# Sixteen gather buffers instead of eight in the expert stage of a transformer layer, and a new order of the last attention tile's jobs

### Which function is being tuned?

```python
def attention(x):                       # H=16, Q_LORA=192, KV_LORA=64, ROPE=NOPE=64, V=128
    q = ((x @ Wqa) @ Wqb) -> heads;  kv = x @ Wkva -> c_kv (64), k_pe (64)
    q_pe, k_pe = rope(q_pe), rope(k_pe)
    k_nope, v = split(c_kv @ Wkvb)
    probs = softmax(causal(q_full @ k_full.T * 128 ** -0.5))
    return (probs @ v) @ Wo

def ffn(x):                             # E=16, I=176, K=2, shared width 352
    scores = softmax(x @ gate_w)
    topk_w, topk_idx = top_k(scores, 2)
    y = sum_k topk_w[k] * (silu(g_e) * u_e) @ w_down[e]     # e = topk_idx[k]
    return y + (silu(g_s) * u_s) @ shared_down

x = x + attention(layernorm(x))
out = x + ffn(layernorm(x))
```

### Which lines change?

There are sixteen gather buffers: eight as before, and eight in the memory of the queries `qT`, which is free after the last scores. Gather n goes to buffer n mod 16 and waits for the send of block n - 16; the result buffers `m_ys` and the semaphores `m_out` stay eight. The unrolled rounds of the gathers, the transposes and the sends are of sixteen blocks now, with pads over two rounds instead of four. On SP, the first gathers are split around the turn of the last output, and the other DMAs of the last two tiles stand between other gathers. On POOL, five sends stand ahead of the last norm instead of one, eleven ahead of the last `picks` instead of nine, fifteen ahead of the last scatter instead of thirteen. Gates, up and down products of the last tile move from after blocks 8, 9 and 12 to after 10, 11 and 14, the second table from 13 to 15 to 15 to 18, and the load of the dense part from block 20 to 22. On DVE, the making of the first table is cut into three pieces, after units 10, 11 and 12 of the last tile instead of all after 11, and `taken_blocks` moves from unit 13 of that tile to after the router of tile NT - 2.

```diff
--- before.py
+++ after.py
@@ -51,7 +51,8 @@
 UPRE = [sum(UNITS[:i]) for i in range(TB)]
 EARLY = 32
 FULL = NMT - E
-PAD_ROUNDS = 4
+XG = 16
+PAD_ROUNDS = 2
 LN_STEPS = 14
 NEWTON = 3
 XS = 2
@@ -261,7 +262,7 @@
         xn_s = [sem(f"xn_made{k}") for k in range(2)]
         scattered = [sem(f"scattered{k}") for k in range(2)]
         stored = [sem(f"stored{k}") for k in range(2)]
-        xg_in = [sem(f"xg_in{k}") for k in range(8)]
+        xg_in = [sem(f"xg_in{k}") for k in range(XG)]
         m_out = [sem(f"m_out{k}") for k in range(8)]
         c_loaded = [sem(f"c_loaded{k}") for k in range(8)]
 
@@ -322,7 +323,12 @@
 
         q_mem = qT[:, :, :, :].rearrange("p t a n -> p (t a n)").bitcast(F32)
         os_mem = pT[:, 1, :, :, :].rearrange("p a g n -> p (a g n)").bitcast(F32)
-        xg, _ = carve(work, 2 * NPE, (XB, ROW), F16)
+        xg_a, _ = carve(work, 2 * NPE, (XB, ROW), F16)
+        xg_b, _ = carve(q_mem, 0, (XB, ROW), F16)
+
+        def xg(k, a, b):
+
+            return (xg_a if k < XB else xg_b)[:, k % XB, a:b]
         pT_mem = pT[:, 0, :, :, :].rearrange("p a g n -> p (a g n)").bitcast(F32)
         xgT, p_at = carve(pT_mem, 0, (2, 2, KD, P), F16)
         m_hs, p_at = carve(pT_mem, p_at, (2, 2, I_E), F16)
@@ -509,13 +515,13 @@
 
             def expert_rows(n, q):
                 row = sp.value_load(tab[0:1, 0, ds(n, 1)], min_val=0, max_val=DUMMY)
-                sp.dma_start(xg[:, q, :], lists[ds(row, P), :]).then_inc(xg_in[q], 16)
+                sp.dma_start(xg(q, 0, ROW), lists[ds(row, P), :]).then_inc(xg_in[q], 16)
 
             def early_rows(first, last):
                 for n in range(first, last):
-                    if n >= XB:
-                        sp.wait_ge(m_out[n % XB], 16 * (n // XB))
-                    expert_rows(n, n % XB)
+                    if n >= XG:
+                        sp.wait_ge(m_out[n % XB], 16 * (n // XB - 1))
+                    expert_rows(n, n % XG)
 
             def write_pad(e):
                 row = sp.value_load(free_i[0:1, ds(e, 1)], min_val=0, max_val=DUMMY - P)
@@ -525,40 +531,44 @@
             for par in range(2):
                 sp.wait_ge(scattered[par], 16 * TOPK * (NT // 2 - 1))
             load_residual(NT - 1)
-            early_rows(0, XB)
+            early_rows(0, 6)
             turn_output(NT - 1, 1)
+            early_rows(6, XB)
+
+            sp.wait_ge(s.s_made, 2 * unit_of(NT - 1, units(NT - 1)))
+            early_rows(XB, 10)
             turn_hidden(NT - 2)
-            early_rows(XB, XB + 1)
+            early_rows(10, 18)
             store_dense(NT - 2)
             turn_x2(NT - 1)
-            early_rows(XB + 1, XB + 6)
-            turn_hidden(NT - 1)
-            early_rows(XB + 6, XB + 10)
-            store_dense(NT - 1)
             sp.wait_ge(s.used_ready, 1)
             sp.dma_start(lists[DUMMY:DUMMY + P, :], pad[:, :]).then_inc(s.pads, 16)
-            early_rows(XB + 10, EARLY)
+            early_rows(18, 21)
+            turn_hidden(NT - 1)
+            early_rows(21, 25)
+            store_dense(NT - 1)
+            early_rows(25, EARLY)
 
             sp.wait_ge(s.tab_ready, 2)
             sp.wait_ge(s.used_ready, 2)
             for par in range(2):
                 sp.wait_ge(scattered[par], 16 * TOPK * NT // 2)
             sp.wait_ge(s.pads, 16)
-            with sp.Fori(EARLY // XB, EARLY // XB + PAD_ROUNDS) as m:
-                for q in range(XB):
-
-                    sp.wait_ge(m_out[q], m * 16)
-                    own_wait(sp)
-                    expert_rows(m * XB + q, q)
+            def later_rows(m, q):
+
+                sp.wait_ge(m_out[q % XB], m * 32 + (16 * (q // XB) - 16))
+                own_wait(sp)
+                expert_rows(m * XG + q, q)
+
+            with sp.Fori(EARLY // XG, EARLY // XG + PAD_ROUNDS) as m:
+                for q in range(XG):
+                    later_rows(m, q)
                     if q % 2:
-                        write_pad((m - EARLY // XB) * (E // PAD_ROUNDS) + q // 2)
+                        write_pad((m - EARLY // XG) * (E // PAD_ROUNDS) + q // 2)
             sp.wait_ge(s.pads, 16 * (E + 1))
-            with sp.Fori(EARLY // XB + PAD_ROUNDS, NMT // XB) as m:
-                for q in range(XB):
-
-                    sp.wait_ge(m_out[q], m * 16)
-                    own_wait(sp)
-                    expert_rows(m * XB + q, q)
+            with sp.Fori(EARLY // XG + PAD_ROUNDS, NMT // XG) as m:
+                for q in range(XG):
+                    later_rows(m, q)
             for q in range(XB):
                 sp.wait_ge(m_out[q], 16 * (NMT // XB))
 
@@ -870,7 +880,7 @@
                 for a in range(2):
                     for k in range(KD):
                         last = pe_.transpose(tt[par][:, (2 * a + k) * P:(2 * a + k + 1) * P],
-                                             xg[:, q, a * D + k * P:a * D + (k + 1) * P], id16[:, :])
+                                             xg(q, a * D + k * P, a * D + (k + 1) * P), id16[:, :])
                 last.then_inc(s.m_xT, 1)
 
             def expert_of(n):
@@ -929,47 +939,47 @@
                     pe_.wait_ge(s.tab_ready, 2)
                     read_expert(n + 3, n + 3 - EARLY)
                     e.append(held_expert(n + 3 - EARLY))
-                xg_transposes(n + 4, (n + 4) % XB, n % 2, (n + 4) // XB)
+                xg_transposes(n + 4, (n + 4) % XG, n % 2, (n + 4) // XG)
                 expert_down(n, n % 2, e[n])
                 if n == 1:
                     out_projection(NT - 1)
                 if n == 2:
                     down(NT - 2)
-                if n == 8:
+                if n == 10:
                     gates(NT - 1)
-                if n == 9:
+                if n == 11:
                     ups(NT - 1)
-                if n == 12:
+                if n == 14:
                     down(NT - 1)
-                if n == 15:
+                if n == 18:
                     turn_table(2, ("down", NT - 1))
 
             nc.disable_value_cache = False
-            with pe_.Fori(EARLY // XB, NMT // XB - 1) as m:
+            with pe_.Fori(EARLY // XG, NMT // XG - 1) as m:
                 e = [held_expert(k) for k in range(3)]
-                for q in range(XB):
-                    n = m * XB + q
+                for q in range(XG):
+                    n = m * XG + q
                     h_transposes(n, q % 2)
                     expert_up(n + 2, q % 2, e[q + 2])
-                    if q + 3 < XB:
+                    if q + 3 < XG:
                         e.append(expert_of(n + 3))
                     else:
 
-                        read_expert(n + 3, q + 3 - XB)
-                        e.append(held_expert(q + 3 - XB))
-                    xg_transposes(n + 4, (q + 4) % XB, q % 2, m + (q + 4) // XB)
+                        read_expert(n + 3, q + 3 - XG)
+                        e.append(held_expert(q + 3 - XG))
+                    xg_transposes(n + 4, (q + 4) % XG, q % 2, m + (q + 4) // XG)
                     expert_down(n, q % 2, e[q])
             nc.disable_value_cache = True
             e = [held_expert(k) for k in range(3)]
-            for q in range(XB):
-                n = NMT - XB + q
+            for q in range(XG):
+                n = NMT - XG + q
                 h_transposes(n, n % 2)
                 if n + 2 < NMT:
                     expert_up(n + 2, n % 2, e[q + 2])
                 if n + 3 < NMT:
                     e.append(expert_of(n + 3))
                 if n + 4 < NMT:
-                    xg_transposes(n + 4, (n + 4) % XB, n % 2, (n + 4) // XB)
+                    xg_transposes(n + 4, (n + 4) % XG, n % 2, (n + 4) // XG)
                 expert_down(n, n % 2, e[q])
 
 
@@ -1198,11 +1208,11 @@
             xg_copy(3, 1)
             for n in range(EARLY):
                 expert_round(n // XB, n % XB, n)
-                if n == 8:
+                if n == 10:
                     gate_act(NT - 1)
-                if n == 9:
+                if n == 11:
                     hidden_hi(NT - 1)
-                if n == 20:
+                if n == 22:
                     for par in range(2):
                         act.wait_ge(stored[par], 16 * NT // 2)
                     act.wait_ge(s.side_made, JOB["down", NT - 1] + 1)
@@ -1603,8 +1613,12 @@
                 dve.wait_ge(s.normed, NT)
                 dve.wait_ge(s.slot_s, 2 * (NT - 2))
                 full_blocks()
+
+            def early_table():
                 link(dve.tensor_tensor_scan(ends[:, :], ones_e[:, :], tiles_e[:, :], 0.0, ALU.mult, ALU.add))
                 link(dve.tensor_scalar(jump[:, :], tiles_e[:, :], -float(P), float(LIST), ALU.mult, ALU.add))
+
+            def early_slots():
                 block_of_slot()
                 link(dve.scalar_tensor_tensor(t_row, iota_p_sb[:, 0:1], float(P), t_row, ALU.mult, ALU.add))
                 dve.sem_inc(s.tab_made, 1)
@@ -1653,10 +1667,12 @@
                     search(t, k)
```

(47 more changed lines are left out.)

### What did one profiled run look like?

How to read it: one execution, slowest core, us unless ns; L and a number is a source line. 1 busy time by engine, 2 the same in 40 slices (tenths; PEclk the granted TensorE clock), 3 DMA queues, 4 the chain that set the end, 5 groups by cost and what they waited for, 6 DMA issues and landing times.

```text
span 1840.2 us, 45771 instructions
## 1 busy us (share of the span) xinstructions
PE 1557.4 (85%) x16420; PEld 1106.2 (60%) x16421; DVE 1314.9 (71%) x2969; ACT 1031.3 (56%) x2344; POOL 983.1 (53%) x1597
## 2 busy tenths in 40 slices
PE   8765888999879999998799999978999997678880
PEld 3243566766656767666567766655767665456550
DVE  1365877788767877887687788877877887355556
ACT  1243565666656666665466666655666665356650
POOL 3024567655466776644686665647685324433340
PEclk9787999999999999999899999999999999899995
DMA  6337533212235333213533323143531202254418
GB/s 165 86 98 113 88 68 61 45 35 53 59 71 104 73 62 62 43 26 60 108 70 66 61 58 60 26 91 70 88 72 36 46 23 58 71 181 125 118 58 275
DMA packets 333664, 144.11 MB, mean 78 GB/s; under 512 B 277168, under 2 KB 328403, under 8 KB 333398
## 3 DMA queue, kind: packets, MB, share of 16 engines
q1 hardware_dynamic: 308624, 105.54, 28.9%
q10 hardware_dynamic: 17926, 19.02, 3.4%
q0 software_dynamic: 6912, 16.83, 2.7%
HBM read 46.78 MB, written 29.53 MB: 41 GB/s over the span
## 4 chain that ended last, share of the span: by engine, by line
PE 47%; DVE 20%; ACT 7%; issue 6%; DMA 5%; SPq 4%; POOL 4%; DVEq 1%; ACTq 0%; POOLq 0%
PE of_ps L633 20%; PE s_ps L633 16%; PE t_ps L789 10%; DVE pT L1547 5%; DVE smax L1518 3%; ACT pT L979 3%; SPq L431 2%; DVE smax L1522 2%; DMA y_exp<-probs,work 1%; DMA work<-lists 1%; DVE nmax L1526 1%; DVE nmax L1529 1%; ACT probs L1103 1%; DVE work L1353 1%; ACT probs L1108 1%
## 5 line engine op out<-in xcount | busy, mean ns | idle before, releaser
L1547 DVE TENSOR_TENSOR pT<-t_ps,pT 128x512 f16<-128x512 f32 (+3 forms) x688 | 409.5, 598 | 178.3 <-ACT pT L979 175.5
L979 ACT CAST pT<-t_ps 128x512 f16<-128x512 f32 (+3 forms) x688 | 354.6, 515 | 290.1 <-PE t_ps L789 288.8
L633 PE MATMUL s_ps<-kT,qT 128*128 128x512 f16 (+3 forms) x2304 | 494.5, 329 | 7.5 <-DMA kT<-ks_sb 4.1
L789 PE MATMUL t_ps<-id,probs 128*128 128x128 f32 x2304 | 385.1, 282 | 69.5 <-ACT probs L1103 26.2
L789 PEld LDWEIGHTS t_ps<-id,probs 128*128 128x128 f32 x2304 | 259.5, 143 | 170.4 <-issue 81.2
L1103 ACT ACTIVATE probs<-s_ps,nmax,fac 128x640 f32<-128x640 f32 (+3 forms) x256 | 269.0, 1051 | 2.3 <-DVE nmax L1526 2.3
L633 PEld LDWEIGHTS of_ps<-ckv,pT 128*128 128x128 f16 x6912 | 242.3, 98 | 43.0 <-DVE o_sb L1381 10.5
L633 PE MATMUL of_ps<-weights,xT 128*128 128x512 f16 (+1 forms) x960 | 220.6, 369 | 55.5 <-DVE ks_sb L1342 22.6
L633 PE MATMUL of_ps<-ckv,pT 128*128 128x64 f16 x6912 | 259.2, 193 | 8.1 <-DVE o_sb L1381 7.7
L633 PEld LDWEIGHTS s_ps<-kT,qT 128*128 128x128 f16 x2304 | 219.5, 99 | 76.6 <-issue 6.9
L633 PEld LDWEIGHTS of_ps<-weights,xT 128*128 128x128 f16 x960 | 83.7, 102 | 144.7 <-DVE ks_sb L1342 25.9
(11 more groups left out here) (215 smaller groups left out, 2444.2 us busy)
## 6 DMA issues: line engine op xcount, KB each, us to landing
work<-lists SPq DMA_DIRECT2D x80, 128.5 KB, 2.2
wgu_sb<-wgu ACTq DMA_DIRECT2D x2, 2816.0 KB, 10.2
x_sb<-x SPq DMA_DIRECT2D x32, 128.0 KB, 2.5
x<-x SPq DMA_DIRECT2D x32, 128.0 KB, 2.6
dense<-den SPq DMA_DIRECT2D x32, 128.0 KB, 2.7
weights<-dense ACTq DMA_DIRECT2D x1, 4096.0 KB, 17.7
qT<-y_exp SPq DMA_DIRECT2D x16, 256.0 KB, 5.6
work<-y_exp SPq DMA_DIRECT2D x16, 256.0 KB, 7.6
```

The source lines that it names most:

```text
L633: return pe_.matmul(o, a, b, start=start, stop=stop)
L789: last = pe_.transpose(t_ps[:, h, c * P:(c + 1) * P], probs[:, u % 2, g * L + j * P:g * L + (j + 1) * P], id32[:, :])
L979: return act.copy(o, i)
L1547: dve.tensor_tensor(pT[:, u % 2, 1, h, 0:w], t_ps[:, h, 0:w], pT[:, u % 2, 0, h, 0:w], ALU.subtract).then_inc(s.lo_p, 1)
```

### How fast was the old version?

| | |
|---|---|
| median of 3 runs | 1844.24 us (1838.95 to 1846.32) |
| the profiled execution, its own time | 1842.08 us |
| its span in the profile | 1840.2 us |
| mean granted clock of TensorE | 0.947 |
| PE busy | 1557.4 us (85%) |
| DVE, ACT, POOL busy | 1314.9, 1031.3, 983.1 us (71%, 56%, 53%) |

### What was predicted before the run?

PE feeds the end, so all of the expert stage's saving was taken to lie on the path. Terms of 21 and 12 us gave 33 us at most; 26 us were taken, predicting 1818 us, range 1803 to 1836.

### What happened to the run time?

Run time went down by 1.7%.

| | before | after |
|---|---|---|
| median | 1843.27 us (4 runs, 1838.95 to 1846.32) | 1812.04 us (4 runs, 1808.57 to 1815.64) |
| profiled execution, span | 1842.08, 1840.2 us | 1815.64, 1813.8 us |
| mean granted clock | 0.947 | 0.954 |

The ratio is 0.9832, with a 95% interval of 0.9804 to 0.9861: 1.7% faster, 31 us. The profiled execution of the kernel after is the slowest of its four, so the two profiles are only 26.4 us apart.

What follows compares the result with a forecast made beforehand.

Steps and rivals of the forecast that it cites:

- reading of the stall: Expert stage: POOL's norm and scatter precede its second send, eight buffers fill, PE waits 14.9 us for gathers before 1640 us.
- the stage's sum: Expert stage, 80 blocks after the last attention tile: savings of 21 us and 12 us, 33 us at most, 26 taken.
- at most 21 us until 1650 us: Expert stage, 1575 to 1650 us, 19 blocks: 75 - 44 - 10 = 21 us, the 10 for the last tile's products.
- at most 12 us from there to 1750 us: Expert stage, 1650 to 1750 us, 38 blocks in 100 us: 100 - 38 x 2.31 = 12 us.
- The 7 us: Part of the 33 us not taken: norm and x2 turn about 8 us later, SP's single queue, 4 MB dense load.
- 2.31 us for every block: PE's pace in the expert stage where nothing waits: 13 blocks in 30 us at granted clock 1.00.
- The step on the table: DVE, first table: splitting its steps moves under 1 us.
- The feared side: Later norm delays gates, hidden, scatter and second table; PE waits, gathers stay late: 1848 us; slower had chance 0.05.
- The 4.4 us: SP in the expert stage: gathers and pads still issue in one queue, at about 4.4 us a pair of blocks.

### Why was the prediction right, with two steps that missed?

The kernel took 1812.04 us. That is 31.7 us less than the 1843.72 us of the kernel before beside the experiments, and 31.2 us less than its median beside the result. 26 us had been forecast.

**The main cause: a gather waited for the send of the block eight before it, and sixteen buffers lifted that.** With sixteen buffers alone, everything else as before, the kernel took 1825.41 us, 18.3 us of the 31.7. With the new order of sends and last tile's jobs alone, on eight buffers, it took 1837.50 us, 6.2 us less than before. With the first table in three pieces alone it took 1836.61 us, 7.1 us less. The three sum to 31.6 us, but that this is the whole is partly chance. Each of them is known to a few us only (7.1 us lies between 2.0 and 9.8), and by the profiles the first two do not simply add: from the first send to the last, the buffers alone took 15.9 us off, the order alone 3.5 us, and the whole change 25.3 us.

**The prediction's reading of the stall held.** It had said that POOL's norm and scatter held back the sends, that eight buffers then ran full, and that PE stood for it at a falling clock. Before, PE stood 8.14 us until 1583.40 us, and the granted clock of the next 7 us was 0.57. PE's waits for gathers between 1540 and 1800 us went from 28.6 us to 0.9 us, and the granted clock between 1575 and 1650 us from 0.87 to 0.98. Both halves were needed: with the buffers alone PE still stood 5.38 us for a gather that stood on SP behind the turn of the last tile's hidden rows, and with the order alone 7.69 us for a gather whose buffer was still waiting for its send. The Trainium skill, Perfetto Trace Analysis, section "Optimization Strategy" under "Identifying Performance Opportunities", says that the same gap repeating on the engine that should be busy can mean too few buffers; the trace agrees in kind, with 19 waits before, of unequal length, and one after.

**Of the stage's sum one term was right and one too large.** The prediction allowed at most 21 us until 1650 us and at most 12 us from there to 1750 us, and took 26 us of the 33. For the same blocks, by the starts of their transposes, the first stretch gave 20.8 us and the second, 38 blocks, only 5.9 us. Those 38 blocks had taken 97.5 us and not 100, and they then took 91.6 us, 2.41 us each, and not 38 times 2.31. The blocks behind them gave 2.3 us back. By the starts of the sends the whole stage gave 25.3 us. That this is near the 26 us is luck in part. The 7 us were taken off for the later norm, for SP's queue and for the 4 MB load, and what the runs show of these is one wait of 1.8 us. The step that missed is the use of 2.31 us for every block. TensorE's loop took 2.37 us a block when nothing waited (75.9 us for blocks 31 to 63). Unrolled, with all 20 matmuls and transposes a block, it took 2.6 us, with or without free buffers: blocks 24 to 31 took 18.3 us before and 18.5 us after, at a granted clock of 1.00. So part of what had been counted as waiting was the unrolled code itself. The change also adds eight unrolled blocks, since its rounds are of sixteen. With blocks 64 to 71 put back into a loop, the stretch of blocks 63 to 71 went from 21.0 to 18.8 us in the one run of it. Why the unrolled form is slower stays open. Its trace has 32 more register instructions of TensorE in those blocks, and its transposes stand idle there for 2.3 us, for nothing that the profile shows another engine to do.

**The step on the table was wrong.** The prediction gave the cut of the table's steps on DVE under 1 us, without a row for it. Before, ten small steps in a row held DVE for 5 us (1532.3 to 1537.3 us), PE waited 3.68 us for DVE's part of the probabilities, and the granted clock fell to 0.55 behind it, that is to the lower of the two levels (1.2 GHz of 2.4) for nearly all of 2.5 us, with four transposes at 1.09 us instead of 0.63. In pieces, with the same 153 PE instructions, the stretch is 14.6 instead of 18.2 us at a clock of 1.00. The same steps are still done; what changed is how long PE went without DVE. The whole kernel with this change alone took 7.1 us less, and where that goes beyond 3.6 us is not shown. The Trainium skill, Perfetto Trace Analysis, section "Optimizing Scalar/DVE Operations", says that where these engines aren't saturated but cause bubbles on others, breaking up instructions may allow work to be completed sooner. Here it was a run of ten instructions that was broken up, and no single one; the trace agrees in this sense, with PE's longest wait for DVE there at 1.1 us instead of 3.68.

**The feared side did not come.** The prediction had gates, hidden rows, scatter and second table late and PE standing for them. The turn of the last tile's rows did move from 1573.27 to 1581.86 us, 8.6 us later as the prediction had said, but it was needed only after block 10. PE's longest wait for anything in the stage is 1.8 us, for DVE at 1607.54 us behind the last tile's jobs. With the new order alone there is one of 1.7 us for DVE, with the new buffers alone none over 1 us. The 4 MB load did not matter either: PE stood 3.81 us at it before, and not at all with sixteen buffers. SP's queue was no limit: no wait of PE for a gather is left behind 1600 us. The 4.4 us that the prediction gives for a pair of blocks in that queue does not come out of the trace of before, where the pad writes, one for each pair, stand 5.15 us apart (1663.36 to 1740.61 us, 15 steps); after, they stand 5.04 us apart (1619.07 to 1694.60 us).

**From the trace of before alone** the two misses could be read: the unrolled blocks 24 to 31, ahead of the loop, took 2.61 us each at a clock of 1.00, and a window of the last attention tile (1534.0 to 1537.5 us) shows PE busy for 0.57 us of 3.5 us while DVE is busy for 3.17 us.

### What carries over to other kernels?

Depth of buffers and order of the queue are one question: a ring of buffers gives its whole gain only if the DMA that fills it does not stand behind a transfer that waits for the same slow engine, and the order only moves the stall if the ring is too short. Price a helper job on an engine by the longest time for which it keeps the next engine from its input, and by the clock behind that gap, not by its busy time. And before a stretch is priced by the pace of another one, compare the form of the code in both, looped or unrolled.

### What was not expected of the hardware?

Inside the last attention tile PE was busy 0.57 us of 3.5 us while it waited for DVE, and the granted clock was 0.55 in the 2.5 us behind that and 0.80 in the 3 us that followed. With the same work cut up it was 1.00 throughout. The busy time of the same 153 PE instructions was 12.92 us in the one and 11.49 us in the other. And on TensorE, the same 20 matmuls and transposes of a block, with no wait for another engine over 0.2 us and a granted clock of 1.00, took 2.34 us in a loop and 2.63 us unrolled.
